# An audio tower on one core: expert tiles of the first mixture begun at the end of softmax attention

## What was changed

The end of softmax attention is cut short: after the last scores the list holds only the last weighted sum of sequence 7, its heads and the turning of sequence 6. What is left of sequence 7 (projection, square, variance, norm, turning) and the routing of block 1 are spread over the first 20 expert tiles, after the tile step that a table LATE names, in PSUM banks 2 and 3, which those tiles don't use. The first 20 tile steps are written out; the loop starts at tile 20, and there all engines wait for the routing of block 1. The sync engine starts to load tiles once sequence 6 has left its buffer, and before chunk 5 (tiles 20 to 23) it stores chunk 3 and waits for the rows of block 1. The gate's columns move so that the tiles' buffers don't cover them. At the start, the TAIL parts are taken at the same step on all engines, and GpSimd's zeroing is done at that step too.

```diff
-            for n in range(SEQ + 2):
+            for n in range(SEQ):
...
+            yield from (("pv", SEQ - 1, 5), ("heads", SEQ - 1, 1), ("turn", SEQ - 2))
+
+        LATE = {0: (("wo", SEQ - 1), ("square", SEQ - 1)), 2: (("var5", SEQ - 1),), 3: (("norm5", SEQ - 1),),
+                5: (("turn", SEQ - 1),), 6: (("best", 1),), 8: (("weights", 1),), 9: (("place", 1),),
+                10: (("route", 1),), 11: (("route", 1),), 12: (("route", 1),), 13: (("route", 1),)}
...
-        def steps(eng, n_tiles, lag, body):
+        def steps(eng, n_tiles, lag, body, first=4):
...
-            for s in range(4):
-                body(s, s)
-            with eng.Fori(0, (n_tiles - 8) // 8) as i:
+            for s in range(first):
+                body(s, s % 8)
+            with eng.Fori(0, (n_tiles - 4 - first) // 8) as i:
                 for k in range(8):
-                    body(4 + 8 * i + k, (4 + k) % 8)
+                    body(first + 8 * i + k, (first + k) % 8)
...
-        def in_pairs(program, part=None, behind=0):
+        def in_pairs(program, part):
...
-                k = t - (steps - len(TAIL)) - behind
-                for what, n, *at in TAIL[k] if part and k >= 0 else ():
+                k = t - (steps - len(TAIL))
+                for what, n, *at in TAIL[k] if k >= 0 else ():
                     part(what, n, at)
...  (sync engine)
-                sp.wait_ge(sem("rows_kept"), 2 + SEQ * (stage + 1))
+                if stage == 0:
+                    sp.wait_ge(sem("r_sum"), SEQ - 1)
+                else:
+                    sp.wait_ge(sem("rows_kept"), 2 + SEQ * (stage + 1))
...
-                    for c in (2, 3):
-                        load(c, c - 2, (c - 1) * 4)
-                        store(c - 2)
-                    sp.wait_ge(sem("rows_sent"), 16 * TT)
-                    both(4, chunks // 2 - 2)
+                    for c in range(2, chunks):
+                        if c == B0 // 4:
+                            store(c - 2)
+                            sp.wait_ge(sem("rows_sent"), 16 * TT)
+                            load(c, c % 2, (c - 1) * 4)
+                        else:
+                            load(c, c % 2, (c - 1) * 4)
+                            store(c - 2)
...  (TensorE, experts)
-                    pe.wait_ge(sem("rows_kept"), 2 + SEQ)
-                    place(7, 2, slice(TT // 2, TT))
-                    pe.wait_ge(sem("slots"), 2)
+                    pe.wait_ge(sem("slots"), 1)
+                    pe.wait_ge(sem("heads"), 2 * SEQ)
...
+                    if stage == 0 and isinstance(s, int):
+                        for what, n in LATE.get(s, ()):
+                            softmax_part(what, n, ())
+                        if s == B0 - 1:
+                            pe.wait_ge(sem("slots"), 2)
+
+                steps(pe, n_tiles, 3, body, (B0, 4)[stage])
...  (ScalarE)
                 elif what == "var5":
+                    if n == SEQ - 1:
+                        nc.scalar.preload_act_table_set(LN_EXP)
...
+                elif what == "best":
+                    gate_exp(1)
...
-            in_pairs(stage, softmax_part, 1)
+            in_pairs(stage, softmax_part)
...  (VectorE)
-            for _ in gate(1):
-                pass
-            for _ in route_half(1):
-                pass
+            choosing, routing = gate(1), route_half(1)
+
+            def routing_part(what):
+                if what == "best":
+                    for _ in range(4):
+                        next(choosing)
+                elif what == "weights":
+                    for _ in choosing:
+                        pass
+                elif what == "route":
+                    for _ in range(4):
+                        next(routing, None)
...
-                dve.wait_ge(sem("slots"), (2, 4)[stage])
+                dve.wait_ge(sem("slots"), (1, 4)[stage])
...
+                    if stage == 0 and isinstance(s, int):
+                        for what, n in LATE.get(s, ()):
+                            softmax_part(what, n, ())
+                            routing_part(what)
+                        if s == B0 - 1:
+                            dve.wait_ge(sem("slots"), 2)
```

More of the change, by code:

```diff
@@ L226, in audio_tower @@
                         ("rstd5", TP), ("tl", TP), ("nm", TILES * 2 * P), ("ex", 2 * EX),
-                        ("ex2", 2 * STRIPS * HQ), ("gate", 6 * TT * E)):
+                        ("ex2", 2 * STRIPS * HQ)):
             c2.add(name, w)
@@ L260, in audio_tower @@
         EARLY_BANK = {("mean", 0): 3, ("var", 0): 3, ("mean", 1): 2, ("var", 1): 2, ("keys", 0): 3, ("keys", 1): 2,
-                      ("queries", 0): 1, ("queries", 1): 0, ("values", 0): 3}
+                      ("queries", 0): 1, ("queries", 1): 0, ("values", 0): 3, ("wo", SEQ - 1): 3,
+                      ("var5", SEQ - 1): 2, ("turn", SEQ - 1): 3}
         def bank2(what, n):
@@ L337, in audio_tower @@
         cr0 = route_columns(route.n, TT // 2, B0)
+        gate0 = Columns(cr0.n)
+        gate0.add("gate", 5 * TT * E + 3 * TT)
         cr1 = route_columns(FREE + L4 * c4.n, TT, B1)
-        assert cr0.n <= FW and cr1.n <= FFN
+        assert gate0.n <= FW and cr1.n <= FFN
         def f_buf(name, width):
@@ L368, in audio_tower @@
         PARTS, BEHIND = 25, 13
-        def in_pairs(program, part=None, behind=0):
+        def in_pairs(program, part):
             pairs = [program(g, pair) for g in range(G1) for pair in ((0, 1), (2, 3))]
             steps = BEHIND * (len(pairs) - 1) + PARTS
-            for t in range(steps + behind):
+            for t in range(steps):
                 for i, pair in enumerate(pairs):
@@ L587, in stage, with pads @@
                     yield
[L589 to L598, removed]
+            def pads(what, n, at):
+                if what == "setup":
+                    pool.wait_ge(sem("h_done"), L1 + SEQ - 2)
+                    for i in range(4):
+                        nc.gpsimd.memset(x1_of(i)[:, T:TP], 0.0)
+                    for i in range(2):
+                        nc.gpsimd.memset(vz_of(i), 0.0)
+                    nc.gpsimd.memset(s_buf("nm"), 0.0)
+                    nc.gpsimd.memset(s_buf("tl")[:, T:TP], 0.0).then_inc(sem("pads2"), 1)
+            in_pairs(stage, pads)
             def by_slot(ap):
@@ L851, in softmax_part @@
                         pe.wait_ge(sem("rows_kept"), 2 + n)
-                    project(ps[7][:, 0:T], CS.of(smx, "wo"), s_buf("o")[:, 0:T]).then_inc(sem("wo_sum"), 1)
+                    project(bank2(what, n)[:, 0:T], CS.of(smx, "wo"), s_buf("o")[:, 0:T]).then_inc(sem("wo_sum"), 1)
                 elif what == "var5":
@@ L857, in softmax_part @@
                         pe.wait_ge(sem("queries_odd"), n + 4)
-                    project(ps[7][:, 0:T], K("mean"), s_buf("sq5")[:, 0:T]).then_inc(sem("n5_var"), 1)
+                    project(bank2(what, n)[:, 0:T], K("mean"), s_buf("sq5")[:, 0:T]).then_inc(sem("n5_var"), 1)
                 elif what == "turn":
@@ L865, in softmax_part @@
                     for j in range(TILES):
-                        last = nc.tensor.transpose(ps[7][:, j * P:(j + 1) * P], s_buf("tl")[:, j * P:(j + 1) * P],
+                        last = nc.tensor.transpose(bank2(what, n)[:, j * P:(j + 1) * P], s_buf("tl")[:, j * P:(j + 1) * P],
                                                    K("ident"))
@@ L869, in softmax_part @@
                     for j in range(TILES):
-                        last = project(ps[7][:, TP + j * E:TP + (j + 1) * E], s_buf("tl")[:, j * P:(j + 1) * P],
+                        last = project(bank2(what, n)[:, TP + j * E:TP + (j + 1) * E], s_buf("tl")[:, j * P:(j + 1) * P],
                                        CS.of(smx, "gate_w"))
                     last.then_inc(sem("logits"), 1)
-                elif what == "place":
+                elif what == "place" and n == 0:
                     pe.wait_ge(sem("values"), 7)
                     place(7, 1, slice(0, TT // 2))
+                elif what == "place":
+                    pe.wait_ge(sem("n5_rstd"), 2 * SEQ - 1)
+                    place(2, 2, slice(TT // 2, TT))
             def stage(g, lanes):
@@ L1053, in body @@
                         last.then_inc(sem("y_sum"), 1)
-                steps(pe, n_tiles, 3, body)
+                    if stage == 0 and isinstance(s, int):
[4 more added lines that the diff above has]
+                steps(pe, n_tiles, 3, body, (B0, 4)[stage])
                 with pe.Fori(0, 2) as i:
@@ L1238, in gate_exp @@
             def gate_exp(block):
-                W, gt = TT * E, c2.at["gate"][0]
+                W, gt = TT * E, gate0.at["gate"][0]
                 at = [slice(gt + k * W + block * W // 2, gt + k * W + (block + 1) * W // 2) for k in range(4)]
@@ L1297, in softmax_part @@
                         act.wait_ge(sem("n5_out"), n)
-                    go(s_buf("rstd5")[:, 0:T], ps[7][:, 0:T], ACT.Ln, bias=eps).then_inc(sem("n5_rstd"), 1)
```

(25 more changed lines are left out.)

## The computation

```python
h = _L0_tok_ref(x, ...)                                  # tokens from audio features
h = h + _L0_attn_ref(_layernorm(h), ...)                 # gated attention
h = h + _L0_ffn_ref(_layernorm(h), ...)                  # softmax attention, norm, best of 8 experts
h = h + _L1_attn_ref(_layernorm(h, axis=-1), ...)        # four layers of linear attention
h = h + _L1_ffn_ref(_layernorm(h, axis=-1), ...)         # best two of 8 gated experts
# 8 sequences of 371 positions and 128 channels; 8 heads of 16 channels; experts 128 -> 512 -> 128 with gelu
```

## Where the time went without the edit

| | |
|---|---|
| time, median of 3 | 1449.53 us (1449.29 to 1449.63) |
| profiled execution, its own time | 1449.26 us |
| its span in the trace | 1447.4 us |
| TensorE matmul busy | 1223.4 us, 85% |
| VectorE busy | 794.0 us, 55% |
| ScalarE busy | 612.8 us, 42% |
| GpSimd busy | 295.5 us, 20% |
| mean granted TensorE clock | 0.909 |

### One profiled run, no edit

How to read it: one execution, slowest core, us unless ns; L and a number is a source line. 1 busy time by engine, 2 the same in 40 slices (tenths; PEclk the granted TensorE clock), 3 DMA queues, 4 the chain that set the end, 5 groups by cost and what they waited for, 6 DMA issues and landing times.

```text
span 1447.4 us, 32152 instructions
## 1 busy us (share of the span) xinstructions
PE 1223.4 (85%) x12580; PEld 770.8 (53%) x12581; DVE 794.0 (55%) x1627; ACT 612.8 (42%) x1074; POOL 295.5 (20%) x329
## 2 busy tenths in 40 slices
PE   5798796868999997899678998978988978999992
PEld 3455463534555554577355555555555544666661
DVE  3686868445565641444456646566666544333335
ACT  3554444323555543344244544544545442333330
POOL 1211203001222240302421211111124306004106
PEclk9899998967999985799779999989999988999995
DMA  7000000013000000122310000000000002112112
GB/s 260 17 0 1 0 1 0 1 41 149 2 2 2 2 23 15 45 60 62 126 81 11 11 19 18 2 18 2 19 30 17 21 15 64 46 42 65 53 37 87
DMA packets 38056, 53.03 MB, mean 37 GB/s; under 512 B 4368, under 2 KB 32016, under 8 KB 36528
## 3 DMA queue, kind: packets, MB, share of 16 engines
q1 hardware_dynamic: 33328, 41.85, 8.4%
q0 software_dynamic: 4608, 9.45, 2.2%
HBM read 34.01 MB, written 17.27 MB: 35 GB/s over the span
## 4 chain that ended last, share of the span: by engine, by line
PE 68%; DVE 16%; ACT 7%; issue 4%; POOL 3%; DMA 1%; SPq 0%; DVEq 0%; POOLq 0%; ACTq 0%
PE ps L691 35%; PE ps L1050 6%; PE ps L1040 3%; PE ps L1218 3%; PE ps L1097 3%; DVE big L2060 2%; POOL big L615 2%; PE ps L769 2%; ACT big L1256 2%; PE ps L759 2%; PE ps L1215 2%; PE ps L973 2%; PE ps L962 2%; PE ps L959 2%; PE ps L945 1%
## 5 line engine op out<-in xcount | busy, mean ns | idle before, releaser
L691 PE MATMUL ps<-big 16*64 16x64 f32 (+6 forms) x4608 | 331.2, 314 | 46.8 <-DVE big L1524 13.8
L691 PEld LDWEIGHTS ps<-big 16*64 16x64 f32 (+4 forms) x4608 | 169.7, 155 | 150.9 <-issue 87.8
L691 PE MATMUL ps<-big,cst 128*128 128x376 f32 (+3 forms) x400 | 159.5, 523 | 54.2 <-ACT big L1340 20.1
L691 PEld LDWEIGHTS ps<-big,cst 128*128 128x128 f32 x400 | 72.6, 204 | 112.8 <-issue 31.5
L615 POOL DMA_INDIRECT big<-slot_y,slot_no x72 | 68.2, 947 | 256.9 <-DMA slot_y<-big 236.2
L1524 DVE TENSOR_REDUCE big<-ps 128x2 f32<-128x742 f32 (+1 forms) x96 | 88.6, 928 | 49.3 <-PE ps L691 37.1
L691 PE MATMUL ps<-big,lay 128*128 128x376 f32 x256 | 104.4, 545 | 13.3 <-DVE big L2081 7.7
L1256 ACT ACTIVATE big<-ps 128x744 f32<-128x744 f32 (+1 forms) x96 | 75.6, 788 | 91.5 <-PE ps L691 90.5
L1050 PE MATMUL ps<-big 128*128 x832 | 110.5, 276 | 2.3 <-DVE big L1870 1.0
L2060 DVE TENSOR_TENSOR big<-ps,cst 128x768 f32<-128x768 f32 x64 | 58.3, 953 | 97.6 <-PE ps L691 97.6
L1050 PEld LDWEIGHTS ps<-big 128*128 128x128 f32 x832 | 101.1, 192 | 3.6 <-issue 3.6
(11 more groups left out here) (226 smaller groups left out, 2086.7 us busy)
## 6 DMA issues: line engine op xcount, KB each, us to landing
big<-slot_x SPq DMA_DIRECT2D x26, 256.0 KB
slot_y<-big SPq DMA_DIRECT2D x26, 256.0 KB, 2.3
lay<-in_lay SPq DMA_DIRECT2D x8, 581.0 KB, 3.7
slot_x<-h_all SPq DMA_DIRECT2D x4, 1024.0 KB, 13.1
big<-in_w SPq DMA_DIRECT2D x2, 2048.0 KB, 10.4
big<-in_xcol SPq DMA_DIRECT2D x8, 289.8 KB
big<-in_b SPq DMA_DIRECT2D x1, 2048.0 KB, 17.0
big<-in_wa SPq DMA_DIRECT2D x1, 2048.0 KB, 7.4
```

Source lines behind the costliest of these rows:

```text
L691: return mm(out, w, x, start=True, stop=True)
```

## Expected

A serial chain between attention and the first expert tile was taken as the bound, then block 1's rows. Terms: 17 - 6 - 6 - 1 + 2 = 6 us faster, 1443.5 us, range 1437 to 1450.

## On the chip

Change in run time: -1.7%.

The changed kernel takes 1422.82 us (median of four runs, 1421.73 to 1427.80) against 1449.41 us before (median of four as well, 1446.28 to 1449.63): a ratio of 0.983 (95% interval 0.981 to 0.985), 26.6 us faster. The span of the profiled execution falls from 1447.4 to 1420.5 us, and TensorE's mean granted clock rises from 0.909 to 0.921.

A forecast was written before the change was run, and what follows sets the result against it.

The forecast's parts named there:

- VectorE still does the work, so I count 2 us: At the start, one exposed pair of maxes moves beside the gated attention; counted as 2 us gained.
- the one exposed pair of maxima: After the gated attention at the start: 1.76 us of waiting and 1.77 us of work, to move beside that attention.
- begin 17 us earlier: First expert tile's copy can follow sequence 6's rows at 565.0 instead of 581.96 us, so tiles begin about 17 us earlier.
- Given back 13 us: In the expert tiles, losses against the earlier begin: 6 us moved work, 6 us wait before tile 20, 1 us clock.
- late work between the tiles: Work moved from the chain after attention to between expert tiles, with ScalarE's table changes, delays the tiles by 6 us.
- standing still before tile 20: TensorE waits before tile 20 for block 1's rows, some 4 to 6 us; 6 us in the sum.
- the clock after it: After the wait before tile 20, TensorE loses 1 us more to a lowered clock.
- The bound: Before tile 20, block 1's rows: sent from about tile 13's end, 14.9 us, then landing and chunk 5's load, 4 us.
- 4 us of landing and load: After block 1's sends, landing and the load of chunk 5 take an estimated 4 us.
- 16 us of tiles: From routing's end, about the end of tile 13, six tiles to tile 20 take about 16 us or less.
- the forecast had 4: Expert tiles without the start's 2 us: 17 us earlier, less 6, 6 and 1 us, a gain of 4 us.
- The way to end slower: Late parts cost the tiles 12 us, block 1's wait grows to 10 us: 1455.5 us; chance of slower 0.12.

## Afterwards

### Why the prediction was wrong

**The main cause.** At the end of the gated attention TensorE took the first softmax parts one step before VectorE and ScalarE did. Its score products (the products of which VectorE then takes the row maxima) write over the ones whose maxima VectorE has still to take, so they wait for those maxima. But VectorE, a step behind, took them only after its gated work of the next step, and that work needed TensorE's gated products of the same step. Each step became a round trip: TensorE's gated products, VectorE's gated work, VectorE's maxima, TensorE's scores, and only then the next gated products. One such trip in the timeline of the kernel before:

```profile
289.13 7.73 PE L973 MATMUL ps<-big,cst 128*128 128x371 f32 x16
...
297.42 0.54 DVE L1689 COPY big<-ps 128x371 f32<-128x371 f32 x1 [0.70 <-ACT big L1370]
297.88 1.76 DVE L1524 TENSOR_REDUCE big<-ps 128x2 f32<-128x742 f32 x2
298.85 1.73 PE L691 MATMUL ps<-big 32*128 32x371 f32 x8 [1.99 <-DVE big L1524]
```

and the same step in the changed kernel:

```profile
284.58 5.25 PE L991 MATMUL ps<-big,cst 128*128 128x371 f32 x16 [0.25 <-DVE big L1711]
284.90 1.76 DVE L1552 TENSOR_REDUCE big<-ps 128x2 f32<-128x742 f32 x2
...
289.76 0.91 PE L706 MATMUL ps<-big 32*128 32x371 f32 x8
...
290.60 2.76 PE L999 MATMUL ps<-big,cst 128*128 128x371 f32 x8
```

Now the maxima are taken while TensorE runs the next gated products (284.90 lies inside 284.58 to 289.83), and the scores follow without a wait. The stretch from the last pair's rotary products to the transposing of the maxima went from 59.9 to 36.9 us. With TensorE alone moved a step later in the kernel before, and nothing begun earlier, it took 39.2 us and the kernel 1424.9 us against 1451.1; with only TensorE's score products for the maxima moved it took 38.6 us, with only its other parts moved 60.2 us. TensorE's score products waited for maxima four times, 13.8 us in all, in the kernel before and with only the other parts moved, once, 5.1 us, with the score products moved, and not at all in the changed kernel. So the cause is TensorE's being a step ahead at these score products, not that parts start earlier.

**The step that failed: "VectorE still does the work, so I count 2 us" for the start.** For the part of the change that puts all engines at the same step of TAIL, the prediction looked at the one exposed pair of maxima after the gated attention and priced that (3.5 us at most); it put nothing for TensorE's waits in the steps before. The cost lay in the steps before it, where VectorE was idle more than half of the time (26.1 of 59.9 us busy) while TensorE's score products waited 13.8 us for its maxima. With this start alone put into the kernel before it took 1432.9 us against 1451.1: 18.2 us less by the medians, 20.7 by the ratio (0.986, 0.981 to 0.990), where 2 were counted. That term is nearly the whole miss: 1443.5 us was forecast, 1422.8 measured.

**The clock took part in it.** TensorE's products of that stretch took 41.8 us at a granted clock of 0.74 and 28.0 us at 0.93, so 13.8 us of the 23.0 are faster products and 9.2 us less idle time. The clock moved between its two levels (1.2 and 2.4 GHz): the same 16 matmuls took 7.73 us at a granted clock of 0.67 behind a wait (289.13 to 296.86 us; 0.50, the lower level, up to 292.00) and 5.25 us at 1.00, the upper level, in the changed kernel (284.58 to 289.83 us). The Trainium skill, "TensorE: Matmul & The Clock Gate", section "What's actually happening", says that the gate lets pulses through according to how busy TensorE has recently been; the trace agrees, since VectorE's busy time is the same and only TensorE's waits and its clock changed. No run here holds the clock fixed, so the two shares were read from the trace and not separated by a run.

**The tiles came out nearly as forecast.** That they would begin 17 us earlier came true: 17.0. Given back 13 us in the forecast, 11.7 measured. Of that the forecast put 6 us on late work between the tiles; from the first tile's product to that of tile 19 the trace shows 51.84 us before and 54.95 after, 3.1 more. This is net of a better clock: in the first ten microseconds of the tiles the granted clock was 0.50 before (582 to 592 us) and is 1.00 now (548 to 558 us). It put 6 us on standing still before tile 20 and 1 us on the clock after it; TensorE stood still for 6.54 us, the step from tile 19 to tile 20 grew by 10.41 - 3.25 = 7.2 us, and what comes behind grew by 1.4. So the sum came nearer than its terms, one of which was too high and the others too low. The bound was named rightly: routing ends at tile 13, twelve sends take 14.8 us, and from the start of the last one the landing takes 2.23 us and the load 2.72 us. The prediction's own figures, 14.9 us of sends and 4 us of landing and load against 16 us of tiles, come to a wait of about 3 us, not the 6 us in its sum; the wait was longer because the tiles before tile 20 took only 12.4 us from the first send on (592.45 to 604.82 us). With the change of the tiles alone, the start left as before, the kernel took 1446.1 us against 1451.1, 5.9 us less by the ratio (0.996, 0.993 to 0.999), where the forecast had 4.

**The way to end slower** (late parts costing 12 us and a wait of 10 us before tile 20) did not come about: beside ScalarE's four more table loads of 1.28 us each, TensorE waited for ScalarE twice, 2.2 us in all, and the wait for the rows was 6.54 us.

**What no part of the change explains:** the four unchanged layers took 474.2 us before and 469.5 after, softmax attention 236.5 and 239.6. In the seven traces of this study the layers vary from 469.5 to 477.7 us without any change to them, softmax attention from 227.8 to 239.6. These differences, -4.7 and +3.1 us here, are not ascribed to the change. For softmax attention they go with the granted clock: its shortest stretch, 227.8 us, had a mean of 0.96, its longest, 239.6 us, 0.90, at the same count of TensorE's products and almost the same busy time of VectorE (123.6 us). Why the clock differs between these executions stays open.

### What to carry to other kernels

Where several engines take parts of a second program beside a first one, a part that waits for its own predecessor's consumer must not run a step ahead of that consumer: the lag puts the first program's whole chain into the wait, in every step. To find it, list what the busiest engine waits for in the stretch itself, not only behind its end, and look for a consumer that is idle half of the time while the producer waits for it. And price a wait on TensorE with the slower products around it: here faster products gave back 13.8 us, less idle time 9.2.

### What the runs showed that was not expected

- Moving TensorE one step later, a change of one argument, was worth as much (1424.9 us against 1451.1) as the whole change (1422.8 against 1449.4), though it leaves one more pair of scores and maxima exposed. The two were timed beside different executions of the kernel before, and this step was not tried together with the earlier tiles.
- ScalarE's change of its function table cost 1.28 us for each load, without a pause around it: the last function ended at 559.01 us, the load ran from 559.04 to 560.32, and the next function started at 560.33. The Trainium skill, "ScalarE: Activation LUTs", section "What ACT_TABLE_LOAD costs", gives about 1.28 us for the load, which agrees, and a further 1.38 us of draining, which this trace does not show.
- The four layers, which no kernel of this study changed, differed by up to 8 us between the profiled executions, and softmax attention up to the rows of sequence 6 by up to 12 us, in executions with mean granted clocks of 0.906 to 0.921.
